# Graph kernel: transposes that accumulate onto P in PSUM, exp in PSUM, 1/std of the first LayerNorm in W1's rows, three queues reordered

### What does this kernel compute?

```python
# L0, for each of 128 graphs h of 128 nodes x 512 features
z_l, z_g, v = h @ W_lang.T, h @ W_grav.T, h @ W_V.T
zn  = z_l / max(norm(z_l), EPS)
A_l = max(zn @ zn.T, 0) * not_eye
sq  = sum(z_g * z_g)
d2  = max(sq + sq.T - 2 * z_g @ z_g.T, 0)
A_g = exp(-d2 / (2 * sigma * sigma)) * not_eye
K   = w_l * row_stochastic(A_l) + (1 - w_l) * row_stochastic(A_g)   # causal mask
x = layernorm(x + (K @ v) @ W_O.T)
# L1: W = adj * adj
x = layernorm(x + W.T @ x + bias)
```

### What was edited?

P and P^T are now added in PSUM: two transposes accumulate onto P there, and the VectorE adds `scores` and `near` go. The third transpose (1/norm) goes to a bank of its own. Exp reads and writes PSUM in place. The first LayerNorm only subtracts the mean from the data; its 1/std scales the rows of W1, which are split anew for each graph (`w1r`). The old `x1f` pass goes. The queues of ScalarE, VectorE and GpSimd are reordered. The scores' product waits for the second unit's low part only ahead of its last chunk c = 3.

```diff
@@ TensorE
+            def turn_onto(out, tile):
+                return pe.matmul(out, tile, ident[:, :], start=False, stop=True, is_transpose=True,
+                                 skip_group_check=True)
                     if m % GROUP == 0:
                         pe.wait_ge(hu_lo[0], n[m + GROUP])
-                        pe.wait_ge(hu_lo[1], n[m + GROUP])
                     for c in range(C):
+                        if m % GROUP == 0 and c == C - 1:
+                            pe.wait_ge(hu_lo[1], n[m + GROUP])
...
                     pe.wait_ge(x1_lo, n[m - 2])
+                    pe.wait_ge(w1r_lo, n[m - 2])
...
-                        mm = pe.matmul(l1_ps[:, :], w1[:, a, :], x1[:, b, (m - 3) % 2, :],
+                        mm = pe.matmul(l1_ps[:, :], w1r[:, a, (m - 3) % 2, :], x1[:, b, (m - 3) % 2, :],
...
-                    pe.transpose(s[:, 0:P], p_sb[:, m % 2, 0:P], ident[:, :])
+                    turn_onto(s[:, 0:P], p_sb[:, m % 2, 0:P])
                     pe.wait_ge(p_down_set, n[m + 1])
-                    pe.transpose(s[:, P:2 * P], p_down[:, :], ident[:, :])
+                    turn_onto(s[:, P:2 * P], p_down[:, :])
                     pe.wait_ge(norm_set, n[m + 1])
-                    pe.transpose(s[:, 2 * P:3 * P], inv_norm[:, m % 2:m % 2 + 1].broadcast_to([P, P]),
+                    if m >= 1:
+                        pe.wait_ge(over_norm, n[m])
+                    pe.transpose(spare_ps[:, 0:P], inv_norm[:, m % 2:m % 2 + 1].broadcast_to([P, P]),
@@ ScalarE, order of a slot after the change
#  v high; P to SBUF; hu high (first unit); p_down; ht high;
+                    act.activation(x1[:, 0, m % 2, :], res1[:, m % 2, :], ACT.Identity,
+                                   bias=neg_mean[:, m % 2:m % 2 + 1]).then_inc(x1_hi, 1)
+                    act.wait_ge(rstd_set, n[m - 1])
+                    act.activation(w1r[:, 0, m % 2, :], w1f[:, 1, :], ACT.Copy,
+                                   scale=rstd[:, m % 2, 0:1]).then_inc(w1r_hi, 1)
#  ht high; hu high (second unit);
+                    act.activation(s_ps[m % 2][:, P:2 * P], s_ps[m % 2][:, P:2 * P], ACT.Exp, scale=inv_s2,
+                                   bias=exp_bias[:, m % 2:m % 2 + 1]).then_inc(gauss_exp, 1)
#  kt high; ht high; y (was in the middle of the slot)
@@ VectorE, order of a slot after the change
#  res1; v low; stats of res1; the two diagonals; moments of res1; kmix; hu low (first unit); kmat;
+                    dve.scalar_tensor_tensor(x1[:, 1, m % 2, :], res1[:, m % 2, :], moments[:, m % 2, 0, 0:1],
+                                             x1[:, 0, m % 2, :].bitcast(F32), ALU.subtract,
+                                             ALU.subtract).then_inc(x1_lo, 1)
+                    dve.wait_ge(turned, n[m + 1])
+                    dve.tensor_tensor(edges[:, m % 2, 1, :], spare_ps[:, 0:P], mask[:, :], ALU.mult).then_inc(over_norm, 1)
+                    dve.scalar_tensor_tensor(w1r[:, 1, m % 2, :], w1f[:, 1, :], rstd[:, m % 2, 0:1],
+                                             w1r[:, 0, m % 2, :].bitcast(F32), ALU.mult,
+                                             ALU.subtract).then_inc(w1r_lo, 1)
#  wait for exp; edges of the first branch (from s, PSUM); kt low; edges of the second (from s, PSUM);
#  hu low (second unit); res2, its stats and moments (were in the middle of the slot)
-                    dve.tensor_tensor(scores[:, :], s[:, 0:P], p_sb[:, m % 2, 0:P], ALU.add).then_inc(scores_set, 1)
-                    dve.tensor_tensor(near[:, :], s[:, P:2 * P], p_sb[:, m % 2, P:2 * P], ALU.add).then_inc(gauss_arg, 1)
-                    dve.tensor_scalar(x1f[:, :], res1[:, :], moments[:, m % 2, 0, 0:1], rstd[:, m % 2, 0:1],
-                                      ALU.subtract, ALU.mult).then_inc(x1_set, 1)
@@ GpSimd
+                    pool.tensor_scalar(neg_mean[:, p:p + 1], moments[:, p, 0, 0:1], -1.0, None,
+                                       ALU.mult).then_inc(neg_set, 1)
#  neg_mean stands between sq_floor and inv_norm; the rstd step takes the second LayerNorm's
#  moments of a slot earlier; shift comes right after rstd and one ht low part, share ahead of
#  floored, the last ht low part after coef
```

More of the change, by code:

```diff
@@ L80, in build @@
         kt = sb("kt", [P, 2, 2, P], F32R)
-        w1 = sb("w1", [P, 2, P], F32R)
+        w1r = sb("w1r", [P, 2, 2, P], F32R)
         p_sb = sb("p_sb", [P, 2, 2 * P])
@@ L87, in build @@
         near = sb("near", [P, P])
-        gauss = sb("gauss", [P, P])
         edges = sb("edges", [P, 2, 2, P])
@@ L91, in build @@
         kmat = sb("kmat", [P, P])
-        res1 = sb("res1", [P, D])
-        x1f = sb("x1f", [P, D])
+        res1 = sb("res1", [P, 2, D])
         res2 = sb("res2", [P, 2, D])
@@ L110, in build @@
         rstd = sb("rstd", [P, 2, 2])
+        neg_mean = sb("neg_mean", [P, 2])
         shift = sb("shift", [P, 2])
@@ L125, in build @@
         s_ps = [bank("s0_ps"), bank("s1_ps")]
-        kv_ps, l1_ps, setup_ps = bank("kv_ps"), bank("l1_ps"), bank("setup_ps")
+        kv_ps, l1_ps, spare_ps = bank("kv_ps"), bank("l1_ps"), bank("spare_ps")
         wlang_in = [sem(f"wlang_in{e}") for e in range(C)]
@@ L141, in build @@
         gate_exp, gate_ops = sem("gate_exp"), sem("gate_ops")
-        w1_sum, w1_hi, w1_lo = sem("w1_sum"), sem("w1_hi"), sem("w1_lo")
+        w1_sum = sem("w1_sum")
         ht_hi, ht_lo = sem("ht_hi"), sem("ht_lo")
@@ L150, in build @@
         turned = sem("turned")
-        scores_set, over_norm, gauss_arg, gauss_exp = sem("scores_set"), sem("over_norm"), sem("gauss_arg"), sem("gauss_exp")
+        over_norm, gauss_exp = sem("over_norm"), sem("gauss_exp")
         edges_l, edges_g = sem("edges_l"), sem("edges_g")
@@ L156, in build @@
         kv_mm, res1_set, stats1, moments1 = sem("kv_mm"), sem("res1_set"), sem("stats1"), sem("moments1")
-        x1_set, x1_hi, x1_lo = sem("x1_set"), sem("x1_hi"), sem("x1_lo")
+        neg_set, x1_hi, x1_lo = sem("neg_set"), sem("x1_hi"), sem("x1_lo")
+        w1r_hi, w1r_lo = sem("w1r_hi"), sem("w1r_lo")
         l1_mm, res2_set, stats2, moments2 = sem("l1_mm"), sem("res2_set"), sem("stats2"), sem("moments2")
@@ L175, in build @@
         set_a = [kv_ps, l1_ps, s_ps[0], s_ps[1]]
-        set_b = [v_ps, hu_ps[0], hu_ps[1], setup_ps]
+        set_b = [v_ps, hu_ps[0], hu_ps[1], spare_ps]
         PRODUCTS = [(0, 0, set_a, "l"), (1, 1, set_b, "g"), (2, 3, set_a, "vo")]
@@ L201, in unit @@
             return kind, c, m - m % C + c + 1
-        early_banks = [*hu_ps, setup_ps]
+        early_banks = [*hu_ps, spare_ps]
         def early_bank(m, k):
@@ L291, in _ @@
             for _ in range(WARM_UP):
-                pe.matmul(setup_ps[:, :], x1[:, 0, 0, 0:P], x1[:, 0, 0, :], start=True, stop=True)
+                pe.matmul(spare_ps[:, :], x1[:, 0, 0, 0:P], x1[:, 0, 0, :], start=True, stop=True)
             for n, (left, right, banks, kind) in enumerate(PRODUCTS):
@@ L343, in _ @@
             pe.wait_ge(ident_set, 3)
-            pe.wait_ge(w1_lo, 1)
+            def turn_onto(out, tile):
+                return pe.matmul(out, tile, ident[:, :], start=False, stop=True, is_transpose=True,
+                                 skip_group_check=True)
             def slot(m, t, n):
@@ L447, in _ @@
             act.wait_ge(w1_sum, 2)
-            act.activation(w1[:, 0, :], w1f[:, 1, :], ACT.Copy).then_inc(w1_hi, 1)
             act.wait_ge(xt_in[0], 16)
@@ L471, in slot @@
                 if m < B:
+                    act.wait_ge(v_mm, n[m + 1])
+                    if m >= 2:
+                        act.wait_ge(kv_mm, n[m - 1])
+                    act.activation(v[:, 0, m % 2, :], v_ps[:, :], ACT.Copy).then_inc(v_hi, 1)
                     act.wait_ge(p_mm, n[m + 1])
                     act.activation(p_sb[:, m % 2, :], s_ps[m % 2][:, 0:2 * P], ACT.Copy).then_inc(p_out, 1)
-                    act.wait_ge(v_mm, n[m + 1])
-                    act.activation(v[:, 0, m % 2, :], v_ps[:, :], ACT.Copy).then_inc(v_hi, 1)
                 if m < B - GROUP:
@@ L484, in slot @@
                                    bias=neg_half_sq[:, m % 2:m % 2 + 1]).then_inc(p_down_set, 1)
+                split_next(0)
+                if 2 <= m <= B + 1:
+                    act.wait_ge(neg_set, n[m - 1])
+                    if m >= 4:
+                        act.wait_ge(l1_mm, n[m - 3])
+                    act.activation(x1[:, 0, m % 2, :], res1[:, m % 2, :], ACT.Identity,
[3 more added lines that the diff above has]
+                                   scale=rstd[:, m % 2, 0:1]).then_inc(w1r_hi, 1)
+                if m % C == 0 and m + 7 < B:
+                    split_ht(m + 7)
+                split_next(1)
+                if m < B - GROUP:
+                    act.wait_ge(hu_mm[1], n[m + 5])
+                    act.activation(hu_out(0, m + C, 1), by_graph(hu_ps[1][:, :]), ACT.Copy).then_inc(hu_hi[1], 1)
+                if m < B:
+                    act.wait_ge(turned, n[m + 1])
```

(132 more changed lines are left out.)

### What did one profiled run look like?

How to read it: one execution, slowest core, us unless ns; L and a number is a source line. 1 busy time by engine, 2 the same in 40 slices (tenths; PEclk the granted TensorE clock), 3 DMA queues, 4 the chain that set the end, 5 groups by cost and what they waited for, 6 DMA issues and landing times.

```text
span 1302.4 us, 22602 instructions
## 1 busy us (share of the span) xinstructions
PE 1250.2 (96%) x6422; PEld 1052.3 (81%) x6422; DVE 1137.8 (87%) x3244; ACT 631.4 (48%) x1318; POOL 716.2 (55%) x1547
## 2 busy tenths in 40 slices
PE   9999999999999999999999999999999999999994
PEld 8888888888888888888888888888888888888872
DVE  5489889899889899888998988998988988988986
ACT  5445454454454455444545454544454544554442
POOL 3255556555556555546555546556555556555553
PEclk9999999999999999999999999999999999999996
DMA  8102222212222211222211222211222211221101
GB/s 300 33 17 89 90 89 97 89 45 75 89 96 89 89 56 65 89 97 89 89 64 57 89 97 89 89 68 52 89 97 89 89 75 46 89 97 58 65 28 46
DMA packets 42696, 105.48 MB, mean 81 GB/s; under 512 B 3504, under 2 KB 3632, under 8 KB 38576
## 3 DMA queue, kind: packets, MB, share of 16 engines
q1 hardware_dynamic: 42672, 105.20, 22.6%
HBM read 71.63 MB, written 33.55 MB: 81 GB/s over the span
## 4 chain that ended last, share of the span: by engine, by line
PE 87%; DVE 9%; issue 4%; POOL 0%; ACT 0%; POOLq 0%; DVEq 0%
PE hu_ps L317 33%; PE v_ps L327 21%; PE s_ps L365 14%; PE l_ps L381 7%; PE kv_ps L355 5%; DVE x1f L633 3%; DVE hu L519 1%; PE s_ps L396 1%; PE s_ps L394 1%; PE s_ps L392 1%; PE s_ps L401 1%; DVE edges L626 1%; DVE scores L617 1%; PE s_ps L306 1%; PE kv_ps L306 1%
## 5 line engine op out<-in xcount | busy, mean ns | idle before, releaser
L317 PE MATMUL hu_ps<-ht,u_w 128*128 128x512 f32 x1902 | 474.5, 391 | 0.0
L317 PEld LDWEIGHTS hu_ps<-ht,u_w 128*128 128x128 f32 x1902 | 349.3, 188 | 66.0
L327 PE MATMUL v_ps<-vo_w,ht 128*128 128x512 f32 x1536 | 384.2, 399 | 0.0
L327 PEld LDWEIGHTS v_ps<-vo_w,ht 128*128 128x128 f32 x1536 | 279.0, 188 | 54.4
L365 PEld LDWEIGHTS s_ps<-hu,ht 128*128 128x128 f32 x1536 | 198.7, 191 | 49.2 <-issue 41.6
L365 PE MATMUL s_ps<-hu,ht 128*128 128x256 f32 x1536 | 206.3, 284 | 29.8 <-DVE hu L519 29.8
L474 ACT ACTIVATE p_sb<-s_ps 128x256 f32<-128x256 f32 x128 | 49.2, 385 | 330.9 <-PE s_ps L365 330.9
L678 POOL TENSOR_TENSOR ht<-xt,ht 128x512 fp32r<-128x512 f32 x128 | 171.5, 1352 | 5.0 <-ACT ht L434 5.0
L519 DVE TENSOR_TENSOR hu<-hu_ps,hu 128x512 fp32r<-128x512 f32 x254 | 170.3, 671 | 3.7 <-ACT hu L460 3.4
L718 POOL TENSOR_SCALAR var_eps<-moments 128x2 f32<-128x2 f32 (+1 forms) x129 | 29.9, 232 | 253.2 <-DVE moments L612 253.2
L652 DVE TENSOR_TENSOR res<-kv_ps,xn 128x512 f32<-128x512 f32 x128 | 88.1, 688 | 74.7 <-PE kv_ps L355 74.6
(11 more groups left out here) (115 smaller groups left out, 1978.7 us busy)
## 6 DMA issues: line engine op xcount, KB each, us to landing
xt<-xt_dram SPq DMA_DIRECT2D x32, 1024.0 KB, 6.4
xn<-x_dram SPq DMA_DIRECT2D x32, 1024.0 KB, 5.4
out_dram<-y SPq DMA_DIRECT2D x128, 256.0 KB, 2.0
xt<-w_lang_dram SPq DMA_DIRECT2D x4, 256.0 KB, 4.2
xt<-w_grav_dram SPq DMA_DIRECT2D x1, 1024.0 KB, 7.7
xn<-w_v_dram SPq DMA_DIRECT2D x1, 1024.0 KB, 10.0
xn<-w_ot_dram SPq DMA_DIRECT2D x1, 1024.0 KB, 12.1
bias<-bias_dram SPq DMA_DIRECT2D x1, 256.0 KB, 9.5
```

The source lines that it names most:

```text
L317: mm = pe.matmul(ps[:, :], u_w[:, a, kind, row_at[d] + c - d, :], ht[:, b, (m // C) % 2, d, :, :], start=(d == 0 and (a, b) == PASSES[0]), ...
L327: mm = pe.matmul(v_ps[:, :], ht[:, a, (m // GROUP) % 2, c, m % GROUP, :], vo_w[:, b, c, :], start=(c == 0 and (a, b) == PASSES[0]), stop=( ...
```

### What were the times without the change?

| | before |
|---|---|
| time, median of 3 | 1304.51 us |
| profiled execution, span | 1302.4 us |
| TensorE busy | 1250.2 us (96%) |
| VectorE busy | 1137.8 us (87%) |
| ScalarE busy | 631.4 us (48%) |
| GpSimd busy | 716.2 us (55%) |
| chain that ended last, by engine | PE 87%, DVE 9%, issue 4% |
| 120 to 1240 us: TensorE busy | 565.10 + 526.09 us of 1120 |
| 1240 to 1302.4 us: TensorE busy | 41.53 us of 62.4 |

### What was predicted before the run?

TensorE was taken to set the time, busy 1091 of 1120 us. From 1304.5 us, 29 us for the wait and 1 us for the tail came off: 1274.5 us, with 1269 to 1288 in 8 cases of 10.

### Faster or slower?

New time over old: 1.0289, so slower.

The changed kernel took 1341.85 us, median of four runs (1341.56 to 1342.22), against 1304.02 us for the kernel before, the median of four runs, the three from above and one more: a ratio of 1.0289, 95% interval 1.0275 to 1.0304. It is slower by 37.8 us.

A forecast was written before the change was run, and what follows sets the result against it.

The forecast's parts named there:

- The scores' product's wait for the low part of hu, 29 us: TensorE's wait once per group of four graphs: placed 1.07 us later, it covers stalls up to 1.0 us, gaining 29 us.
- The edges out of GpSimd's way: VectorE's second edges, 1.38 us beside GpSimd's ht, read PSUM and should no longer be held; part of the 29 us.
- TensorE goes on setting the time: From 120 to 1240 us TensorE, busy 1091 of 1120 us, sets the time; its matmuls and four transposes stay the same.
- the adds, the shorter passes and the exp in PSUM: Adds taken off VectorE, shorter passes and exp in PSUM: off the path, giving nothing by themselves.
- The rival that was named: GpSimd holds w1r's and x1's low parts 1.4 us each; K v some 0.6 us late per group: 1323 us; slower 0.05.
- The tail, 1 us: Last graph, chain through VectorE: loses x1f's 0.56 us and part of 1/std's wait, less small GpSimd steps; 1 us net gain.

### Why was the prediction wrong?

**The main cause of the slowdown** is the order of the queues. The changed kernel puts the 1/std of the first LayerNorm, and the scaling of W1's rows that needs it, ahead of exp in ScalarE's queue, and puts the second LayerNorm's additions and statistics at the end of VectorE's. With that, VectorE, GpSimd and ScalarE form a ring that carries its delay from one slot to the next: VectorE's edges to its moments 5.3 us, GpSimd's six small steps to 1/std 3.0 us, ScalarE's steps from w1r to exp 1.9 us, then the next edges. That is 9.6 to 10.1 us a slot and up to 1.5 us more at each turn of the loop, 80.3 us for eight slots, against 9.42 us a slot, 75.4 us for eight, of TensorE's work. Moving only the two steps that scale W1's rows (`w1r`) behind exp brought the changed kernel from 1341.85 to 1270.75 us; putting only the second LayerNorm's additions and statistics back in the middle of VectorE's slot brought it to 1278.88 us. Either is enough: with either the chain that ended last runs through TensorE again, for 95% and 97% of the span, against 5% in the changed kernel.

**The scores' product's wait for the low part of hu, 29 us: right.** The prediction said that a wait 1.07 us later covers stalls of at most 1.0 us, 29.8 us in all. The kernel before with that wait moved and nothing else took 1276.37 us, against 1304.67 us for the kernel before in the same session, 28.3 us less. In the changed kernel this wait is gone too.

**The edges out of GpSimd's way: right.** Read from PSUM, they take 0.28 us beside a GpSimd pass over ht, where they had taken 1.38 us.

**The failed step: that TensorE goes on setting the time, so that the new order of the queues has no price.** The prediction took TensorE's time from the kernel before ("TensorE's own work stays") and said that the adds, the shorter passes and the exp in PSUM "lie off the path"; its sum has no term for the reordering, and it gives no reason for that. An engine that is off the path need not stay off it. VectorE's busy time did fall, from 1137.8 to 1001.7 us, and still the way round through three queues, in which VectorE waits, came to 80.3 us in eight slots against TensorE's 75.4. The prediction priced removed operations and one moved wait, and did not walk the new order once around: from the diagonals through GpSimd to 1/std, on to exp, and back to the diagonals. Most of the durations stood in the profile before: GpSimd's inv_norm 572 ns, exp_bias 294, var_eps 232, rstd 708, and 0.7 us for most of VectorE's 512-wide passes.

**The rival that was named was another.** It had GpSimd hold w1r's and x's low parts ahead of kt's low part, so that K v starts late, for 1323 us. K v does start late, and w1r's low part is held once per group (0.95 us instead of 0.36). But with kt's split into its two parts moved ahead of w1r's low part and of the wait for exp (x's low part still stood ahead of it), K v's wait fell from 35.0 to 2.2 us and the kernel still took 1334.12 us. The late K v is where the ring meets TensorE and not the cause.

**The tail, 1 us: about right in size, in part by luck, and hidden by the ring.** From the start of the sixth K v from the end to the end of the span the kernel before took 52.8 us, and so did the old kernel with only the wait moved. The changed kernel took 56.2 us there, and with the w1r move 51.3 us, 1.4 us less. That is the difference of two larger changes, 3.2 us less behind the start of the last K v and 1.8 us more ahead of it, and no run shows which parts of the change make them. In all, the changed kernel with the w1r move is 5.6 us faster than the old one with the wait alone (1270.75 against 1276.37). Most of that lies in the loop, where eight slots take 75.69 us against 75.97; its cause stays open.

The Trainium skill, "Perfetto Trace Analysis", section Identifying the Most-Contended Engine, says to optimize first the engine with the highest occupancy (for TensorE it looks at other measures than busy time). This case's trace differs: the change cut VectorE, the busiest engine behind TensorE, by 136 us, and the kernel became slower, because a ring over three engines, none busy for more than 75% of the span, set the time.

### What carries over to other kernels?

Before pricing a reordering, walk it once around: start at an operation, follow each release into the next engine's queue with all that stands in front of it there, until you are back at the same operation one slot later, and compare that sum with the slot of the engine that sets the time. A step that needs a long chain of another engine belongs behind the steps that release others, as late as its own reader allows: here the same instructions cost 1341.85 or 1270.75 us by the place of two small ones in each slot. And when the engine that should bind waits a little in every slot, look at the share of the chain (TensorE 5%) and not at the wait that it shows.

### What did the runs show of the hardware that was not expected?

A VectorE pass delays a GpSimd step inside the ring. The changed kernel's timeline:

```profile
609.82 0.76 DVE L630 SCALAR_TENSOR_TENSOR x<-res,moments,x 128x512 fp32r<-128x512 f32 x1 [0.36 <-ACT x L500]
...
609.91 0.75 POOL L734 TENSOR_SCALAR var_eps<-moments 128x2 f32<-128x2 f32 x1
```

GpSimd's var_eps is a step on two elements of each partition. It takes 232 ns on average in the kernel before and 0.75 us here. It ends 0.08 us after x's low part, which reads two SBUF tensors. On average it takes 609 ns in the changed kernel and 230 ns where x's low part comes behind it (the second LayerNorm put back). In the changed kernel the second edges, with one input in PSUM, run beside a GpSimd pass at their usual 0.28 us. The Trainium skill, "SBUF — State Buffer", section Who interferes with whom, says that a VectorE instruction with two SBUF inputs contends with a GpSimd instruction that reads SBUF; the trace agrees, with 0.75 us against 0.23.

The loop's own register work takes up to 1.5 us of VectorE at each of 14 turns. With the w1r steps moved TensorE did not wait for it; in the changed kernel it stood in the chain, since VectorE was part of the ring.
